# Attention fed by a second, channel-major load of x, with LayerNorm folded behind the q, k and v products

## The chip, the cores and the metric

The program runs on one core of a Trainium2 chip. A core has TensorE (PE: matrix products and transposes into PSUM), VectorE (DVE), ScalarE (ACT), GpSimd (POOL) and SyncE (SP, which here only issues transfers). The engines run their own instruction streams in order and wait for each other through semaphores. The metric is the device time of the whole program in microseconds (us); lower is better.

## The reference, cut to what matters

Four convolution-style stages run over x of shape (2, 192, 112, 112). The change touches only the attention half of the first one, a window transformer over 8 x 8 tokens with 8 heads of 24 channels:

```python
h = _layernorm(xw, ln1_g, ln1_b)                 # xw: (windows, 64, 192)
qkv = (h @ qkv_w).reshape(-1, N, 3, nh, hd)
q, k, v = (qkv[:, :, 0], qkv[:, :, 1], qkv[:, :, 2])
attn = softmax(einsum('bnhd,bmhd->bhnm', q, k) * scale, axis=-1)
o = einsum('bhnm,bmhd->bnhd', attn, v).reshape(-1, N, C)
a = o @ proj_w + proj_b + xw
```

The MLP on `a`, an edge filter stage, a 7 x 7 block with GRN and a merged 13 x 13 depthwise convolution follow. Their code is the same in both kernels.

## The kernel before, in words

A block is 128 tokens, that is two windows; there are NB = 196 blocks and 98 pairs of blocks. `attention` writes its result for all blocks to X in SBUF and takes the first 951 us of the program. Every engine runs one fully unrolled loop over steps t = 0 to 204. In step t it works on several blocks at once, each at another stage: `t.back(k)` is block t - k. The order of the code inside `body` is the order on the engine, and a wait that is not met holds up everything behind it on that engine.

What happens to a block before the change, with its line numbers:

- SP loads 128 x 192 numbers of x, tokens on partitions, into one of 12 slots (L352). DVE takes mean and variance (L440, L446). POOL forms the reciprocal deviation for a pair (L403, L407) and writes the normalized xn (L414).
- PE turns xn so that channels lie on partitions (L553, L554). ACT and DVE split the turned values into a rounded part and a rest (hi and lo; L513, L514 on ACT, L467, L468 on DVE), once for each pair.
- PE forms v for each block (L631: five products of 192 columns), and q and k directly in channel-major form, with 24 channels spread over 32 rows (L658: per block ten products of 256 columns, the columns being the tokens of the pair).
- ACT copies v into a block-diagonal form (L535) and q, k out of PSUM with a bias (L543).
- PE forms the scores (L647, 16 small products), DVE takes the row maximum and subtracts it (L479, L483), ACT takes the exponential (L505), PE turns the probabilities (L619), DVE or ACT copies them (L474 on odd blocks, L526 on even ones).
- PE multiplies by v (L593), DVE divides by the row sum (L451, L455), PE turns the result (L603), ACT copies it (L520), PE projects it (L611, L612), and DVE adds the residual x into X (L462).

PSUM has 8 banks of 512 numbers per partition. The scores use the first 128 columns of banks 0 to 3. The projection's result `psPJ` lies in bank 1 and the turned attention output `psOT` in bank 2, behind the scores. The code never lets PE write one part of a bank while DVE reads another, so PE waits before L603 until DVE has subtracted the maximum from scores formed earlier:

```python
pe.wait_ge(q["shifted"], b.upto(3))
```

Here b is block t - 8, so that wait asks for the scores of block t - 6, which DVE handles in its step t - 1. Line numbers of rows below that were taken from the trace are those of this kernel.

Of the kernel before, what the change touches and what calls it, by code (L numbers as in the profile page):

```python
# [14 lines left out]
ALU = mybir.AluOpType  # L15
# [3 lines left out]
C = 192  # L19
KC = 2  # L20
# [268 lines left out]
def attention(nc, a, d, X, PS, expanded, stack):  # L289
    s = Scope(nc, "att", stack)  # L290
    XR = 12
    QK, W = 4 * 128, 4 * 128 + C
# [16 lines left out]
    hb = s.sb("hb", [128, 2, 256], F32R)
    qk = s.sb("qk", [128, 2, 4, 256])  # L310
    vbd = s.sb("vbd", [128, 4, 2, 4, 2, HD + 1])
    mx = s.sb("mx", [128, 2, NH])
    p = s.sb("p", [128, 3, 512])
# [4 lines left out]
    raw = p[:, :, :].rearrange("p a b -> p (a b)")[:, 0:2 * W].rearrange("p (s w) -> p s w", s=2)  # L318

    psS = PS[:, 0:4, 0:128]  # L320
    psPV = PS[:, 6, 192:392]
# [3 lines left out]
    psQK = [PS[:, 5, 256 * i:256 * i + 256] for i in range(2)]  # L325
    psV = PS[:, 6, 0:C]
    psT = PS[:, 7, :]
    psB = PS[:, 5, 0:4]
    psVB = PS[0:CH, 5, 8:8 + KC]
    psPB = PS[96:97, 6, 0:C]  # L330

    wloaded, ready, loaded = s.sem("wloaded"), s.sem("ready"), s.sems("loaded", 4)
    names = ("cleared", "bias", "bias_kept", "pbias", "weights", "high", "split",
             "stats", "aggr", "var_ok", "rstd", "xn_ready", "xt", "h_high", "h_ready", "qk", "qk_ready", "v", "v_ready",
             "scores", "max", "shifted", "probs", "pt", "pt_ready", "pv", "recip", "o_ready", "ot", "ot_ready",
             "proj", "resid")
    q = {x: s.sem(x) for x in names}
    LOADS = 3 + 3 + 6 + 1 + 1
    READY = 4 + 4 * 2
    HEAD, LAG = 28, 9  # L340
    taps = Taps(nc, a, d, X, s)

    with nc.Block() as block:
        @block.sync
        def _(sp):
            def body(t):
                freed = at_hand(sp, t.n - XR + 1)
                if t.reached(4):
                    sp.wait_ge(q["stats"], t.n - 3)
                if t.reached(XR):  # L350
                    sp.wait_ge(q["resid"], freed)
                sp.dma_start(x[:, t.buf(XR), :], d["x"][bass.ds(t.n, 1)].rearrange("o p c -> (o p) c")).then_inc(loaded[t.buf(4)], 16)  # L352

            for j in range(4):
                body(Step(0, j, 2 * NB))
            w = a["L0_conv_qkv_w"]
            sp.wait_ge(q["cleared"], 1)
            for at_, (lo, hi), slot in (((0, 128), (0, 128), 0), ((0, 64), (128, 192), 1), ((64, 128), (128, 192), 1)):
                sp.dma_start(raw[at_[0]:at_[1], slot, 0:QK].rearrange("p (h e) -> p h e", e=32)[:, :, 0:HD],
                             w[lo:hi, 0:2 * C].rearrange("p (h e) -> p h e", e=HD)).then_inc(wloaded, 16)  # L360
                sp.dma_start(raw[at_[0]:at_[1], slot, QK:W], w[lo:hi, 2 * C:3 * C]).then_inc(wloaded, 16)
# [3 lines left out]
            sp.dma_start(pbrow[96:97, :], a["L0_conv_proj_b"].partition_broadcast(1)).then_inc(wloaded, 16)  # L365

# [11 lines left out]
        def _(pool):  # L378
            nc.gpsimd.memset(p[:, :, :], 0.0).then_inc(q["cleared"], 1)
            nc.gpsimd.memset(mhalf[:, :], -0.5).then_inc(ready, 1)  # L380
            nc.gpsimd.memset(vbd[:, :, :, :, :, :], 0.0).then_inc(ready, 1)
            pool.wait_ge(q["cleared"], 1)
            pool.wait_ge(ready, 2)
            nc.gpsimd.memset(ot[96:97, :, 0, :], 1.0).then_inc(ready, 1)
            pool.wait_ge(ready, 3)
            nc.gpsimd.memset(ident[:, :], 0.0).then_inc(q["cleared"], 1)
            pool.wait_ge(q["cleared"], 2)
            nc.gpsimd.affine_select(out=ident[:, :], in_=ident[:, :], compare_op=ALU.not_equal, fill=1.0, base=0,
                                    pattern=[[-1, 128]], channel_multiplier=1).then_inc(ready, 1)

            def body(t):
# [5 lines left out]
                if u.n == 5:  # L397
                    taps.deviation(pool)
                both = slice(t.buf(4) - 1, t.buf(4) + 1)
                reached = at_hand(pool, t.n + 1)  # L400
                pool.wait_ge(ready, READY)
                pool.wait_ge(q["aggr"], reached)
                nc.gpsimd.tensor_scalar(ve[:, :], mv[:, both, 1], 1e-5, None, ALU.add).then_inc(q["var_ok"], 1)  # L403
                pool.wait_ge(q["var_ok"], u.n + 1)
                if t.reached(2):
                    pool.wait_ge(q["xn_ready"], t.n - 1)
                nc.gpsimd.tensor_tensor(rs[:, :], ve[:, :], mhalf[:, :], ALU.pow).then_inc(q["rstd"], 1)  # L407
                reached, freed = at_hand(pool, u.n + 1), at_hand(pool, u.n)
                pool.wait_ge(ready, READY)
                if u.reached(1):  # L410
                    pool.wait_ge(q["xt"], freed)
                pool.wait_ge(q["rstd"], reached)
                for i in range(2):
                    nc.gpsimd.tensor_scalar(xn[:, i, :], x[:, t.buf(XR) - 1 + i, :], mv[:, t.buf(4) - 1 + i, 0:1], rs[:, i:i + 1],  # L414
                                            ALU.subtract, ALU.mult).then_inc(q["xn_ready"], 1)
# [3 lines left out]
        def _(dve):  # L419
            dve.wait_ge(ready, 4)  # L420
# [3 lines left out]

            def weights():
                dve.wait_ge(wloaded, 16 * LOADS)
                split_weights(nc, dve, q["high"], (raw[:, 0, :], raw[:, 1, :]), (gb[:, 0, 0:1], gb[:, 0, 1:2]),
                              (wa[0][:, :], wb[0][:, :]), (wa[1][:, :], wb[1][:, :])).then_inc(q["split"], 1)
                dve.wait_ge(q["bias"], 1)
                nc.vector.tensor_copy(qbias[:, :], psB).then_inc(q["weights"], 1)  # L430
                nc.vector.tensor_copy(vbias[:, :], psVB).then_inc(q["bias_kept"], 1)
                dve.wait_ge(q["pbias"], 1)
                nc.vector.tensor_tensor(wp[96:97, 0, :], psPB, pbrow[96:97, :], ALU.add).then_inc(q["weights"], 1)
                dve.wait_ge(q["split"], 1)

            def body(t):
                b = t
                if b.inside(NB):
                    dve.wait_ge(loaded[b.buf(4)], 16 * (b.turn(4) + 1))
                    nc.vector.bn_stats(out=st[:, b.buf(2), :], in_=x[:, b.buf(XR), :]).then_inc(q["stats"], 1)  # L440
                    if b.reached(4):
                        dve.wait_ge(q["xn_ready"], b.n - 3)
                    reached = at_hand(dve, b.n + 1)
                    dve.wait_ge(ready, READY)
                    dve.wait_ge(q["stats"], reached)
                    nc.vector.bn_aggr(out=mv[:, b.buf(4), :], in_=st[:, b.buf(2), :]).then_inc(q["aggr"], 1)  # L446
                b = t.back(7)
# [9 lines left out]
                b = t.back(9)  # L457
                if b.inside(NB):
                    if b.n == taps.FIRST:
                        taps.all_stored(dve)  # L460
                    dve.wait_ge(q["proj"], b.n + 1)
                    nc.vector.tensor_tensor(at(X, b.n), psPJ, x[:, b.buf(XR), :], ALU.add).then_inc(q["resid"], 1)  # L462
                b = t.back(2)
                if b.inside(NB) and b.j % 2 == 0:
                    u = b.pair()
                    dve.wait_ge(q["h_high"], u.n + 1)
# [3 lines left out]
                if b.inside(NB) and b.j % 2 == 1:  # L470
                    dve.wait_ge(q["pt"], b.n + 1)
                    if b.reached(2):
                        dve.wait_ge(q["pv"], b.n - 1)
# [1412 lines left out]
```

## Time and profile before

| | us |
|---|---|
| Median of 3 runs | 3505.97 (3504.12 to 3508.14) |
| Profiled execution, span from first to last instruction | 3511.0 |
| PE busy | 3360.7 (96%) |
| DVE busy | 2622.2 (75%) |
| ACT busy | 1975.1 (56%) |
| POOL busy | 1131.0 (32%) |

The profiled execution is known by its span only; it is 5.0 us (0.14%) above the median. Busy times overlap, so they don't add up to the span. Durations of PE products overlap as well: a product starts while the one before it is still draining, so the cost of a product in a row of products is read from start to start and not from its duration.

### The profile page before, as it was taken

The page shows a single profiled execution, that of the slowest core. Times are in us where ns is not written, and L with a number is a line of the kernel's source. Part 1 is how long each engine was busy: PE and PEld are TensorE (multiplying, and loading weights), DVE is VectorE, ACT ScalarE, POOL GpSimd, SP SyncE. Part 2 cuts the span into 40 slices and gives each one's busy share as a digit, 9 for nine tenths or more (in the row PEclk, how much of TensorE's full clock was granted, in tenths as well). Part 3 has the DMA queues.
Part 4 walks back from the last instruction along what each step waited for, and adds up shares of the span by engine and source line. Part 5 has one row for each costly group of instructions (what it writes and reads, how often), then busy time and mean ns, then how long its engine had stood idle before and what let it go on. Part 6 is the DMA issues. An engine that isn't in the chain of part 4 may idle for free. (4 is left out here: it accounts for less than half of the span.)

```text
span 3511.0 us, 87129 instructions
## 1 busy us (share of the span) xinstructions
PE 3360.7 (96%) x31876; PEld 3244.3 (92%) x31876; DVE 2622.2 (75%) x6359; ACT 1975.1 (56%) x5704; POOL 1131.0 (32%) x1954
## 2 busy tenths in 40 slices
PE   7999999999799999999978869999999899999999
PEld 6888888889699999999978869989999899999999
DVE  5777777777556767676769989988999788875554
ACT  4666666666444444444436656768999655532222
POOL 3333333333244444444413310004444466640000
PEclk9999999999999999999989989999999999999999
DMA  1466677720101111111157866745555688877775
GB/s 36 126 192 194 198 236 236 237 80 24 30 22 51 52 50 53 49 53 49 54 144 243 265 205 186 199 145 158 166 166 166 198 233 235 236 227 227 226 224 175
DMA packets 447566, 530.71 MB, mean 151 GB/s; under 512 B 78245, under 2 KB 306730, under 8 KB 447146
## 3 DMA queue, kind: packets, MB, share of 16 engines
q1 hardware_dynamic: 421802, 505.86, 48.4%
q10 hardware_dynamic: 25344, 19.27, 1.7%
q8 instruction: 260, 4.26, 0.5%
q14 instruction: 160, 1.31, 0.1%
HBM read 379.62 MB, written 258.67 MB: 182 GB/s over the span
## 5 line engine op out<-in xcount | busy, mean ns | idle before, releaser
L1461 PE MATMUL PS<-dw_grid,dw_mats 128*128 128x196 f32 (+1 forms) x3840 | 626.4, 327 | 34.2 <-DVE dw_mats L1393 34.2
L1461 PEld LDWEIGHTS PS<-dw_grid,dw_mats 128*128 128x128 f32 x3840 | 625.6, 192 | 34.7 <-issue 34.6
L1276 PE MATMUL PS<-mlp_w,mlp_hid 128*128 128x192 f32 x2352 | 414.4, 326 | 0.5 <-ACT mlp_hid L813 0.5
L1389 DVE COPY dw_grid<-X 32x392 f32<-32x392 f32 (+1 forms) x480 | 290.2, 604 | 163.7 <-PE PS L1461 149.5
L1276 PEld LDWEIGHTS PS<-mlp_w,mlp_hid 128*128 128x128 f32 x2352 | 378.6, 190 | 0.8 <-ACT mlp_hid L813 0.8
L1816 PE MATMUL PS<-grn_gain,down_hi 128*128 128x384 f32 x1176 | 353.5, 362 | 11.0 <-POOL X_low L1769 11.0
L813 ACT ACTIVATE mlp_hid<-PS,mlp_b 128x256 f32<-128x256 f32 x588 | 246.9, 471 | 113.3 <-PE PS L804 113.3
L1769 POOL TENSOR_TENSOR X_low<-X,down_hi 128x128 fp32r<-128x128 f32 x196 | 216.1, 1103 | 146.3 <-ACT down_hi L1779 146.3
L535 ACT ACTIVATE att_vbd<-PS 64x96 f32<-64x96 f32 x784 | 194.4, 248 | 110.3 <-PE PS L631 103.5
L1127 POOL COPY X<-mlp_x 128x192 f32<-128x192 f32 x196 | 111.5, 569 | 435.5 <-DVE mlp_x L1203 435.2
L1428 ACT ACTIVATE dw_res<-PS,dw_brow 128x196 f32<-128x196 f32 x192 | 81.5, 425 | 298.7 <-PE PS L1461 298.7
L543 ACT ACTIVATE att_qk<-PS,att_qbias 128x256 f32<-128x256 f32 x392 | 164.7, 471 | 150.0 <-PE PS L658 150.0
L1817 PE MATMUL PS<-grn_gain,down_low 128*128 128x192 f32 x980 | 247.5, 253 | 0.0
L1203 DVE TENSOR_TENSOR mlp_x<-PS,X 128x192 f32<-128x192 f32 x196 | 70.1, 358 | 223.2 <-PE PS L1276 142.8
L1816 PEld LDWEIGHTS PS<-grn_gain,down_hi 128*128 128x128 f32 x1176 | 223.0, 190 | 11.1 <-issue 11.1
L813 ACT ACTIVATE hid_hid<-PS,hidw_b 128x256 f32<-128x256 f32 x490 | 201.0, 471 | 36.6 <-PE PS L804 36.1
L403 POOL TENSOR_SCALAR att_ve<-att_mv 128x2 f32<-128x2 f32 x98 | 22.5, 230 | 591.2 <-DVE att_mv L446 591.2
L414 POOL TENSOR_SCALAR att_xn<-att_x,att_mv,att_rs 128x192 f32<-128x192 f32 x196 | 197.7, 1017 | 20.1 <-POOL att_rs L407 20.1
L1057 PE MATMUL PS<-sobel_wf,sobel_edge 128*128 128x192 f32 x1176 | 199.8, 330 | 0.0
L1788 DVE TENSOR_TENSOR down_low<-down_hid,down_hi 128x640 fp32r<-128x640 f32 x196 | 162.2, 828 | 45.6 <-ACT down_hi L1779 45.0
L1057 PEld LDWEIGHTS PS<-sobel_wf,sobel_edge 128*128 128x128 f32 x1176 | 194.0, 193 | 0.0
L479 DVE TENSOR_REDUCE att_mx<-PS 128x8 f32<-128x512 f32 x196 | 135.6, 692 | 74.1 <-PE PS L647 74.1
(247 smaller groups left out, 10223.5 us busy)
## 6 DMA issues: line engine op xcount, KB each, us to landing
scratch_hid<-hid_hid SPq DMA_DIRECT2D x196, 320.0 KB, 3.4
down_hid<-scratch_hid SPq DMA_DIRECT2D x196, 320.0 KB, 3.7
scratch_wide<-scratch_taps SPq DMA_DIRECT2D x64, 960.0 KB
dw_raw<-scratch_wide SPq DMA_DIRECT2D x96, 640.0 KB, 4.4
scratch_wide<-scratch_taps SPq DMA_DIRECT2D x64, 768.0 KB
dw_raw<-scratch_wide SPq DMA_DIRECT2D x96, 512.0 KB, 3.7
scratch_u<-mlp_u SPq DMA_DIRECT2D x56, 378.0 KB, 3.0
att_x<-in_x SPq DMA_DIRECT2D x196, 96.0 KB, 2.0
```

The lines of the kernel that those rows point to most:

```text
L414: nc.gpsimd.tensor_scalar(xn[:, i, :], x[:, t.buf(XR) - 1 + i, :], mv[:, t.buf(4) - 1 + i, 0:1], rs[:, i:i + 1], ALU.subtract, ALU.mult).t ...
L535: last = nc.scalar.activation(vbd[64 * e:64 * e + 64, b.buf(4), w, :, e, 0:HD], src, ACT.Identity)
L543: nc.scalar.activation(qk[:, u.buf(2), ch, :], psQK[i], ACT.Identity, bias=qbias[:, ch:ch + 1]).then_inc(q["qk_ready"], 1)
L813: last = nc.scalar.activation(place(m), self.psU[i][:, e * 256:(e + 1) * 256], ACT.Gelu, bias=self.b1[:, m:m + 1])
L1057: last = nc.tensor.matmul(self.psF(t, j), self.edge[:, t.buf(2), k, j, :], self.wf[:, k, :], start=False, stop=(k == self.KT - 1 and (j % ...
L1276: last = nc.tensor.matmul(psD[i], hid[:, p.buf(2), m, i * 128:(i + 1) * 128], w2[:, m, :], start=(m == 0), stop=(m == MC - 1))
L1389: last = nc.vector.tensor_copy(dst, src)
L1461: last = nc.tensor.matmul(dst[:, :, ys, :], m, src, start=(i == 0), stop=(i == len(steps) - 1))
L1769: nc.gpsimd.tensor_tensor(X_low[b.n][:, :], kept(b), as_f32(hi[:, b.buf(HR), KEPT, :]), ALU.subtract).then_inc(q["low_kept"], 1)
L1788: nc.vector.tensor_tensor(low[:, b.buf(R)], hid[:, b.buf(R)], as_f32(hi[:, b.buf(HR), 0:KEPT, :]), ALU.subtract).then_inc(q["low"], 1)
L1816: nc.tensor.matmul(both, hi[:, b.buf(HR), m, :], g.gain[img][:, m, :, :].rearrange("p e c -> p (e c)"), start=(m == 0), stop=False)
L1817: last = nc.tensor.matmul(ps(b, 0), rest, g.gain[img][:, m, 0, :], start=False, stop=False)
```

## The change

- The host passes x a second time as `xt`, with channels on partitions, 256 tokens (a pair of blocks) in a row. SP loads it in two transfers per pair into a ring of three (`TR`).
- xn, its two POOL passes and its four turns per pair on PE are gone. POOL copies `xt` into the rounded part (`ha[0]`, `hb[0:64]`); DVE subtracts for the rest, now from SBUF.
- The LayerNorm mean is removed from the weights once (`average`, `psMean`, `centred`). The reciprocal deviation is applied after the products.
- q, k and v of a block come from one compact product of 576 columns in two halves of 288: L599 into `psA` and L605 into `psB`, five products each, tokens on partitions.
- DVE multiplies the q and k part by the deviation, adds a bias row and spreads 24 channels over 32 (`rows`; L484 for 288 columns, L487 for 96). PE then turns `rows` with four transposes (L640), and ACT copies the turned q and k (one pass of 512 columns in place of two of 256). ACT applies the deviation to v in its four copies.
- The copy of the turned probabilities is on ACT for every block; the DVE copy L474 is gone.
- Stages move: scores are formed one step earlier (t - 4, before t - 5), and so are all later steps. The residual add stays at t - 9 and is now the first thing in a DVE step.
- The preparation of weights comes ahead of the first statistics and has more rounds between PE and DVE.

```diff
@@ DVE @@
+                b = t.back(AHEAD + 6)
+                if b.inside(NB):
...
+                    dve.wait_ge(q["proj"], b.n + 1)
+                    nc.vector.tensor_tensor(at(X, b.n), psPJ, x[:, b.buf(XR), :], ALU.add).then_inc(q["resid"], 1)
...
+                b = t.back(AHEAD)
+                if b.inside(NB):
+                    scale = rs[:, b.buf(4):b.buf(4) + 1]
+                    dve.wait_ge(q["half_a"], b.n + 1)
...
+                    nc.vector.scalar_tensor_tensor(rows[:, b.buf(2), 0:12, 0:HD], psA.rearrange("p (h c) -> p h c", c=HD), scale,
+                                                   qkbias[:, 0:HALF].rearrange("p (h c) -> p h c", c=HD), ALU.mult, ALU.add).then_inc(q["a_kept"], 1)
+                    dve.wait_ge(q["half_b"], b.n + 1)
...
+                b = t.back(2)
+                if b.inside(NB) and b.j % 2 == 0:
+                    u = b.pair()
+                    dve.wait_ge(q["h_high"], 2 * u.n + 2)
+                    nc.vector.tensor_tensor(ha[1][:, u.buf(2), :], xt[:, u.buf(TR), 0:256], as_f32(ha[0][:, u.buf(2), :]), ALU.subtract)
+                    nc.vector.tensor_tensor(hb[64:128, u.buf(2), :], xt[0:64, u.buf(TR), 256:512], as_f32(hb[0:64, u.buf(2), :]), ALU.subtract).then_inc(q["h_ready"], 1)
+                b = t.back(AHEAD + 1)
+                if b.inside(NB):
+                    dve.wait_ge(q["scores"], b.n + 1)
...
@@ PE @@
+                b = t.back(AHEAD)
...
+                    for j, (h, w) in enumerate(terms):
+                        last = nc.tensor.matmul(psA, h, w[:, 0:HALF], start=(j == 0), stop=(j == 4))
...
+                    for j, (h, w) in enumerate(terms):
+                        last = nc.tensor.matmul(psB, h, w[:, HALF:W], start=(j == 0), stop=(j == 4))
...
+                b = t.back(AHEAD + 4)
                 if b.inside(NB):
+                    pe.wait_ge(q["o_ready"], b.n + 1)
+                    pe.wait_ge(q["shifted"], b.upto(4))
```

The instruction order of PE, before, from the product with v (L593) to the first v product of the next block (L631), with the semaphores that each waits for:

```order
L593 MATMUL PS<-att_vbd,att_pt 64x50 [waits att_o_ready,att_v_ready,att_pt_ready]
L593 MATMUL PS<-att_vbd,att_pt 64x50 x7
L603 MATMUL PS<-att_ident,att_o 96x128 [waits att_shifted,att_ot_ready,att_o_ready]
L603 MATMUL PS<-att_ident,att_o 96x128
L611 MATMUL PS<-att_wp,att_ot 128x192 [waits att_shifted,att_resid,att_ot_ready]
L612 MATMUL PS<-att_wp,att_ot 128x192
L619 MATMUL PS<-att_ident,att_p 128x128 [waits att_pt_ready,att_probs]
L619 MATMUL PS<-att_ident,att_p 128x128 x3
L631 MATMUL PS<-att_wa_hi,att_ha_hi 128x192 [waits att_o_ready,att_v_ready,att_h_ready]
```

After the change, one whole block on PE from the scores (L620) to the projection (L665, L666); the ten 288-column products of the next block follow directly:

```order
L620 MATMUL PS<-att_qk 64x64 [waits att_ot_ready,att_resid,att_shifted,att_qk_ready]
L620 MATMUL PS<-att_qk 64x64 x15
L631 MATMUL PS<-att_vbd,att_pt 64x50 [waits att_a_kept,att_o_ready,att_v_ready,att_pt_ready]
L631 MATMUL PS<-att_vbd,att_pt 64x50 x7
L640 MATMUL PS<-att_ident,att_rows 128x128 [waits att_qk_ready,att_b_kept]
L640 MATMUL PS<-att_ident,att_rows 128x128 x3
L648 MATMUL PS<-att_ident,att_p 128x128 [waits att_pt_ready,att_probs]
L648 MATMUL PS<-att_ident,att_p 128x128 x3
L657 MATMUL PS<-att_ident,att_o 96x128 [waits att_ot_ready,att_shifted,att_o_ready]
L657 MATMUL PS<-att_ident,att_o 96x128
L665 MATMUL PS<-att_wp,att_ot 128x192 [waits att_resid,att_shifted,att_ot_ready]
L666 MATMUL PS<-att_wp,att_ot 128x192
```

The turn of the attention output (L603, now L657) waited for `shifted` with ten 256-column products and the next PE step in between; it now asks for the block whose scores (L620) stand seven rows above it, and L640 and L648 stand between.

The order of DVE, before, in a step with an even t, from the statistics to the subtraction of the maximum:

```order
L440 BN_STATS att_st<-att_x 128x6 [waits att_loaded2]
L446 BN_AGGR att_mv<-att_st 128x2 [waits att_stats,att_ready,att_xn_ready]
L451 RECIPROCAL att_ri<-PS 128x8 [waits att_pv]
L455 TENSOR_TENSOR att_o<-PS,att_ri 128x4x2x24 [waits att_ot,att_recip]
L462 TENSOR_TENSOR X<-PS,att_x 128x192 [waits att_proj]
L467 TENSOR_TENSOR att_ha_lo<-PS,att_ha_hi 128x256 [waits att_h_high]
L468 TENSOR_TENSOR att_hb<-PS,att_hb 64x256
L479 TENSOR_REDUCE att_mx<-PS 128x8 [waits att_scores]
L483 TENSOR_TENSOR att_p<-PS,att_mx 128x512 [waits att_pt,att_max]
```

After the change, the same kind of step:

```order
L467 TENSOR_TENSOR X<-PS,att_x 128x192 [waits att_proj]
L471 BN_STATS att_st<-att_x 128x6 [waits att_loaded2]
L476 BN_AGGR att_mv<-att_st 128x2 [waits att_stats,att_ready,att_var_ok]
L484 SCALAR_TENSOR_TENSOR att_rows<-PS,att_rs,att_qkbias 128x12x24 [waits att_turned,att_rstd,att_half_a]
L487 SCALAR_TENSOR_TENSOR att_rows<-PS,att_rs,att_qkbias 128x4x24 [waits att_half_b]
L493 TENSOR_TENSOR att_ha_lo<-att_xt,att_ha_hi 128x256 [waits att_h_high]
L494 TENSOR_TENSOR att_hb<-att_xt,att_hb 64x256
L499 TENSOR_REDUCE att_mx<-PS 128x8 [waits att_scores]
L503 TENSOR_TENSOR att_p<-PS,att_mx 128x512 [waits att_pt,att_max]
L509 RECIPROCAL att_ri<-PS 128x8 [waits att_pv]
L513 TENSOR_TENSOR att_o<-PS,att_ri 128x4x2x24 [waits att_ot,att_recip]
```

The residual add (L467) moved to the front; the two spreading passes (L484, L487) now stand ahead of the low parts (L493, L494), the maximum (L499) and the subtraction (L503); the copy of the probabilities left the odd steps.

## Rows read from the trace of the kernel before

**Rows 1.** Windows view: us; busy of PE, PEld, DVE, ACT, POOL; granted clock; DMA share; GB/s
```profile
200.00:400.00 200.00, 199.68 (x3231) 179.28 (x3229) 147.60 (x368) 135.62 (x409) 63.24 (x87) 1.00 0.60 193
...
936.00:951.00 15.00, 10.48 (x158) 8.23 (x158) 8.37 (x20) 4.23 (x10) 0.00 (x0) 1.00 0.01 2
```

**Rows 2.** Timeline of PE, two blocks: start us, duration us, then the group
```profile
505.01 0.42 PE L603 MATMUL PS<-att_ident,att_o 128*96 128x128 f32 x2
...
505.93 0.60 PE L619 MATMUL PS<-att_ident,att_p 128*128 128x128 f32 x4
506.28 0.33 PE L631 MATMUL PS<-att_wa_hi,att_ha_hi 128*128 128x192 f32 x1
...
506.79 0.27 PE L631 MATMUL PS<-att_wb_lo,att_hb 128*128 128x192 f32 x1
506.99 0.49 PE L647 MATMUL PS<-att_qk 24*64 24x64 f32 x32
507.41 0.38 PE L658 MATMUL PS<-att_ha_hi,att_wa_hi 128*128 128x256 f32 x1
507.63 0.28 PE L658 MATMUL PS<-att_ha_hi,att_wa_lo 128*128 128x256 f32 x1
...
508.57 0.28 PE L658 MATMUL PS<-att_hb,att_wb_lo 128*128 128x256 f32 x1
508.78 0.67 PE L593 MATMUL PS<-att_vbd,att_pt 128*64 128x50 f32 x16
509.39 0.42 PE L603 MATMUL PS<-att_ident,att_o 128*96 128x128 f32 x2
```

**Rows 3.** Timeline of DVE over the same pair of blocks
```profile
501.24 0.36 DVE L462 TENSOR_TENSOR X<-PS,att_x 128x192 f32<-128x192 f32 x1 [0.40 <-PE PS L612]
...
506.12 0.36 DVE L462 TENSOR_TENSOR X<-PS,att_x 128x192 f32<-128x192 f32 x1 [0.40 <-PE PS L612]
506.40 0.41 DVE L467 TENSOR_TENSOR att_ha_lo<-PS,att_ha_hi 128x256 fp32r<-128x256 f32 x1
506.83 0.42 DVE L468 TENSOR_TENSOR att_hb<-PS,att_hb 64x256 fp32r<-64x256 f32 x1
507.60 0.69 DVE L479 TENSOR_REDUCE att_mx<-PS 128x8 f32<-128x512 f32 x1 [0.36 <-PE PS L647]
508.33 0.69 DVE L483 TENSOR_TENSOR att_p<-PS,att_mx 128x512 f32<-128x512 f32 x1
508.94 0.35 DVE L440 BATCH_NORM_STATS2 att_st<-att_x 128x6 f32<-128x192 f32 x1
...
509.52 0.19 DVE L451 RECIPROCAL att_ri<-PS 128x8 f32<-128x8 f32 x1
...
510.50 0.36 DVE L462 TENSOR_TENSOR X<-PS,att_x 128x192 f32<-128x192 f32 x1 [0.40 <-PE PS L612]
```

**Rows 4.** Timeline of PE as attention drains, idle time before it in brackets
```profile
939.80 0.40 PE L603 MATMUL PS<-att_ident,att_o 128*96 128x128 f32 x2 [0.87 <-DVE att_p L483]
```

**Rows 5.** Timeline of DVE as attention drains
```profile
938.96 0.69 DVE L483 TENSOR_TENSOR att_p<-PS,att_mx 128x512 f32<-128x512 f32 x1
```

**Rows 6.** Timeline of PE in the down projection, lines 1816 and 1817 in turn
```profile
2800.14 0.36 PE L1816 MATMUL PS<-grn_gain,down_hi 128*128 128x384 f32 x1
...
2800.43 0.36 PE L1816 MATMUL PS<-grn_gain,down_hi 128*128 128x384 f32 x1
```

**Rows 7.** Timeline of PE at the start of the program
```profile
13.26 0.58 PE L562 MATMUL PS<-att_gb,att_p 128*128 128x1 f32 x2 [1.59 <-DMA att_pbrow<-in_L_conv_proj_b]
...
19.38 1.44 PE L571 MATMUL PS<-att_wp,att_vbias 96*1 96x192 f32 x4 [0.32 <-DVE att_vbias L431]
22.92 0.50 PE L631 MATMUL PS<-att_wa_hi,att_ha_hi 128*128 128x192 f32 x1 [2.11 <-DVE att_hb L468]
...
32.18 0.52 PE L647 MATMUL PS<-att_qk 24*64 24x64 f32 x32
```

**Rows 8.** The tile att_x from 150 to 760 us: landing of its transfers
```profile
DMA to landing us min/median/max: 1.8/2.0/4.3
```

More of the change, by code:

```diff
@@ L324, in attention @@
     psPT = PS[:, 4, :]
[L325 to L335, printed above, removed]
+    psA = PS[:, 5, 0:HALF]
+    psPV = PS[:, 5, HALF:HALF + 200]
+    psB = PS[:, 6, 0:HALF]
+    psV = PS[:, 6, QK - HALF:HALF]
+    psQT = PS[:, 7, :]
+    psMean = [PS[:, i, 0:HALF] for i in range(2)]
+    psVB = PS[0:CH, 7, 0:KC]
+    psPB = PS[96:97, 4, 0:C]
+    wloaded, ready, loaded, tloaded = s.sem("wloaded"), s.sem("ready"), s.sems("loaded", 4), s.sems("tloaded", TR)
+    names = ("cleared", "wide", "bias", "bias_kept", "pbias", "gained", "mean", "centred", "high", "split", "weights",
+             "stats", "aggr", "var_ok", "rstd", "h_high", "h_ready", "half_a", "half_b", "a_kept", "b_kept", "v_ready",
+             "turned", "qk_ready", "scores", "max", "shifted", "probs", "pt", "pt_ready", "pv", "recip", "o_ready", "ot", "ot_ready",
              "proj", "resid")
     q = {x: s.sem(x) for x in names}
-    LOADS = 3 + 3 + 6 + 1 + 1
-    READY = 4 + 4 * 2
-    HEAD, LAG = 28, 9
+    LOADS = 3 + 6 + 1 + 1
+    READY = 6 + 4 * 2
+    HEAD, LAG = 28, AHEAD + 6
     taps = Taps(nc, a, d, X, s)
@@ L365, in _ @@
             sp.dma_start(pbrow[96:97, :], a["L0_conv_proj_b"].partition_broadcast(1)).then_inc(wloaded, 16)
+            for j in range(4):
+                body(Step(0, j, 2 * NB))
             taps.load(sp)
@@ L625, in body @@
                     if b.reached(1):
[L626 to L633 removed]
+                        pe.wait_ge(q["ot_ready"], b.n)
@@ L634, in body @@
+                    for k in range(KC):
+                        last = nc.tensor.transpose(psOT[:, k * 128:(k + 1) * 128], o[:, b.buf(2), k * CH:(k + 1) * CH], ident[:, :])
+                    last.then_inc(q["ot"], 1)
+                b = t.back(AHEAD + 5)
                 if b.inside(NB):
-                    u, half = b.pair(), b.j % 2
-                    pe.wait_ge(q["qk_ready"], u.n * 4 + 4)
+                    pe.wait_ge(q["ot_ready"], b.n + 1)
+                    pe.wait_ge(q["shifted"], b.upto(5))
@@ L637, in body @@
                     if b.reached(1):
-                        pe.wait_ge(q["shifted"], b.n)
-                    if b.reached(4):
-                        pe.wait_ge(q["resid"], b.n - 3)
-                    if b.reached(3):
-                        pe.wait_ge(q["ot_ready"], b.n - 2)
-                    for e in range(2):
-                        for w in range(2):
-                            for hh in range(4):
-                                rows = qk[32 * hh:32 * hh + HD, u.buf(2), :, 128 * half + 64 * w:128 * half + 64 * w + 64]
-                                last = nc.tensor.matmul(psS[64 * w:64 * w + 64, hh, 64 * e:64 * e + 64], rows[:, e, :], rows[:, 2 + e, :], start=True, stop=True)
@@ L648, in body @@
-                    last.then_inc(q["scores"], 1)
-                b = t.back(3)
-                if b.inside(NB):
-                    u, half = b.pair(), b.j % 2
-                    parts = terms(u, slice(0, 256))
-                    if half or u.reached(1):
-                        pe.wait_ge(q["qk_ready"], u.n * 4 + 2 * half)
-                    for i in range(2):
-                        ch = 2 * half + i
-                        for j, (hc, wc) in enumerate(parts):
-                            last = nc.tensor.matmul(psQK[i], wc[:, ch * 128:ch * 128 + 128], hc, start=(j == 0), stop=(j == 4))
-                    last.then_inc(q["qk"], 1)
+                        pe.wait_ge(q["resid"], b.n)
```

347 lines of the change are left out of this document (172 added, 175 removed).

## The prediction

> **What bounds the kernel now.** The change stays inside attention, so I read that stretch, not the chain that ended last (it lies in the last convolution). The windows view comes first [rows 1]: from 200 to 400 us PE is busy 199.68 of 200 us, at a granted clock of 1.00, while DVE is busy 74%, ACT 68% and POOL 32%. The timeline of PE is next, read from start to start because products overlap [rows 2]. It has no gap, so here PE itself sets the pace. The residual add L462 starts at 501.24 and again, two blocks later, at 510.50 [rows 3]: 9.26 us for a pair, 4.63 per block. The timeline of DVE shows waits of 0.35 to 0.40 for PE, so DVE follows PE and has room. The question is then what PE saves, and whether the others still get out of its way.
>
> **What PE saves.** Per block the ten 256-column products, the five of 192 and half of the pair's four turns of xn go; ten products of 288 columns and four transposes of `rows` come. Products of 256 columns start (508.57 - 507.63) / 8 = 0.1175 us apart [rows 2], which is 0.107 for 256 columns at 2.4 GHz and 0.011 on top. In the down projection one product of 384 columns and one of 192 take 2800.43 - 2800.14 = 0.29 together [rows 6], 0.145 on average for 288. So one of 288 costs between 0.120 (its columns alone) and 0.145; I take 0.130, near the row with equal widths. With 0.05 more for the first of a group and the step of 0.20 that stands between the last product and the scores (506.79 to 506.99), the ten take 9 x 0.130 + 0.05 + 0.20 = 1.42. Then come the scores 0.42 (506.99 to 507.41), the product with v 0.61 (508.78 to 509.39), two groups of four transposes at 0.35 (505.93 to 506.28), and turn plus projection 0.92 (505.01 to 505.93). PE's own work is 1.42 + 0.42 + 0.61 + 0.70 + 0.92 = 4.07 per block, 0.56 less than now. Were nothing else late, that would be 0.56 x 188 full blocks = 105 us.
>
> The Trainium skill, page "TensorE: Matmul & The Clock Gate", section "Wait — 56ns, not 53.3ns?", has warm products start N / 2.4 GHz plus about 2.5 ns apart: an estimate of 0.1225 us for 288 columns. By it the ten would be 0.07 shorter and the result 13 us lower. It gives 0.109 for 256 columns, where the trace has 0.1175, so I keep the row.
>
> **What is late next.** The instruction order shows it. L657, the turn of the attention output, waits for `shifted` of the block whose scores PE formed in this same step. Before the change a whole DVE step and 1.37 us of q and k products lay between. Now PE has only the product with v and two groups of transposes there, 0.61 + 0.70 = 1.31 us, while DVE needs the maximum and the subtraction, one behind the other. Behind L657 on PE stand the projection and all products of the next block, and for the projection the next DVE step waits. This closes a ring, which I put together with P = 0 at the start of the block's first product.
>
> Odd step: scores start at 1.42. The maximum starts 0.61 after them (506.99 to 507.60 in rows 2 and 3), the subtraction 0.73 later (507.60 to 508.33) and lasts 0.69 [rows 3]. How long PE then needs is seen as attention drains, where the same wait binds already [rows 4, 5]: the subtraction ends at 938.96 + 0.69 = 939.65 and L603 starts at 939.80, 0.15 later. Then turn and projection, 0.92. Sum 1.42 + 0.61 + 0.73 + 0.69 + 0.15 + 0.92 = 4.52.
>
> Even step: before the maximum DVE also has the low parts. The second half of the products ends 0.09 after scores start (1.42 - 0.20 + 0.29 = 1.51) and the small spreading pass L487 starts some 0.04 later, at 1.55. That pass has 96 columns; rows bound it by the reciprocal of 8 at 0.19 and the add of 192 at 0.36 [rows 3], I take 0.26, and the next may start 0.08 before its end as after L462 (0.36 long, next after 0.28): 0.18. The low parts take 0.43 (506.40 to 506.83) and 0.42 or a little more, say 0.45; reading SBUF in place of PSUM I count at no gain. The maximum starts at 1.55 + 0.18 + 0.43 + 0.45 = 2.61 instead of 2.03, and the step takes 4.52 + 0.58 = 5.10.
>
> The pair takes 9.62, or 4.81 per block, against 4.63: +0.18 x 188 = +33 us.
>
> **Edits that I count at nothing, and their cover.** The big spreading pass L484 (288 columns, about 0.46) lies in the ring only if it is later than the second half's end: the residual add starts 0.19 into the block (505.93 to 506.12), statistics 0.28 after it, L484 0.58 later (508.94 to 509.52), so at 1.05, and is over at 1.51. It just fits; each tenth more costs 0.1 per block. ACT: it loses two 256-column copies per block and the splitting, and gains one 512-column copy and every copy of probabilities; its exponential starts when the subtraction ends and its last copy is over about half a microsecond into the next block, while the next v copies are due at 1.9. POOL: two copies of at most 256 columns replace two passes for xn, early by a whole step. SP issues two more transfers a pair; x lands in 2.0 us, at most 4.3 [rows 8], and is asked for three steps ahead (14 us), while DMA is at 0.60 [rows 1]; 96 KB more a block hides.
>
> **The start.** The weights no longer wait behind four x loads and a clearing, but need more rounds: DVE and PE alternate through bias, gain, mean, centring and split. PE adds eight 288-column products of plain fp32, two passes each. From L571, four passes of 192 columns in 1.44 [rows 7], that is 0.54 a pass, 8.6 us, less half of the present bias work; weights come some 5 us earlier than 13.26, and DVE adds about 4. First product near 26.4 where it is 22.92 now. But scores of block 0 follow one step sooner and without POOL's pass in between; I get about 33 where they start at 32.18 now. I take +1 us, between -4 and +7. The end drains over the same nine steps: nothing.
>
> **Sum.** 3511.0 + 33 + 1 = 3545 for the profiled span. The timed runs lie 5.0 below it, so 3540 us.
>
> **The rivals.**
> 1. The low parts hide after all (DVE is ahead, or the SBUF source makes them short). Every step is then 4.52: -0.11 x 188 + 1 = -20 us, 3486. Against it: they stand ahead of L499 in the program, behind a pass that must wait for the second half. 7%.
> 2. PE stays the bound, 4.07 per block: -104 us, 3402. It needs `shifted` 0.45 us earlier in odd steps; the maximum and the subtraction alone are longer than the 1.31 us beside them. 4%.
> 3. The ring stands but its parts come out smaller: at 0.120 a product and with cheap passes a block is near 4.68, +10 us; a little less and it meets the present pace. 15% for a result within or near no change, 3490 to 3515.
> 4. More is late: at 0.145 a product and L484 over by a tenth, 4.81 + 0.14 + 0.10, so +79 us, 3586. 10%.
> 5. PE now stands still 0.5 to 1.0 us in each block, and its clock could fall to 1.2 GHz; at 1.2 GHz ten products take twice as long, some 1.2 us a block, +220 us. In the drain PE waits 0.87 us every block and the granted clock stays 1.00 [rows 1, 4]. 2%.
>
> **How the numbers follow.** The forecast has 62%, its own range 0.120 to 0.145 a product, the small pass and the start: 3515 to 3578. To leave out no more than 2 in 10 the lower end reaches into rival 3: 3500 to 3580. A difference of 0.2%, 7 us, is what can be told from no change. Slower: the forecast, rival 4, rival 5 and a part of rival 3, 0.78. Same: 0.10 from rival 3. Faster: rivals 1 and 2 and the rest, 0.12.
>
> **What would show it.** In the changed profile: PE busy below full in attention, its idle time before L657 and ended by DVE at L503, about 1.0 us in even steps and 0.45 in odd ones (PE gets there at 3.15, `shifted` at 4.18 and 3.60); the residual add L467 9.6 us apart for a pair; products of 288 columns 0.13 apart; the maximum waiting for L620 in odd steps and for nothing in even ones; the idle time before L467 near 0.8 us in odd steps. I am wrong if PE has no idle time before L657, if L484 waits or ends after 1.6 us, or if L499 starts at the same distance from the scores in both kinds of step.

## The result and the profile after

The changed kernel takes **3557.61 us** (median of 4 runs, 3555.36 to 3561.43); the kernel before, on the same chip, 3505.18 (4 runs, 3504.12 to 3508.14). The ratio is 1.0143 [1.0131, 1.0156]: slower, 17.6 us above the predicted 3540 and inside the range. The profiled spans are 3555.2 and 3511.0 us, 44.2 apart. The forecast was 34 on that scale.

Windows view of the changed kernel, columns as in [rows 1]:
```profile
200.00:400.00 200.00, 182.07 (x2954) 161.82 (x2953) 158.91 (x411) 136.94 (x330) 37.26 (x82) 1.00 0.64 207
```
PE is busy 182 of 200 us where it was busy 199.68 [rows 1]; its granted clock stays 1.00. DVE gained 11 us of work in 200, POOL lost 26.

Timeline of PE, changed kernel, an even step and the odd one behind it; it answers [rows 2]:
```profile
501.85 0.43 PE L599 MATMUL PS<-att_wa_hi,att_ha_hi 128*128 128x288 f32 x1
502.12 0.29 PE L599 MATMUL PS<-att_wa_lo,att_ha_hi 128*128 128x288 f32 x1
502.25 0.30 PE L599 MATMUL PS<-att_wa_hi,att_ha_lo 128*128 128x288 f32 x1
...
503.17 0.29 PE L605 MATMUL PS<-att_wb_lo,att_hb 128*128 128x288 f32 x1
503.40 0.49 PE L620 MATMUL PS<-att_qk 24*64 24x64 f32 x32
...
504.94 0.60 PE L648 MATMUL PS<-att_ident,att_p 128*128 128x128 f32 x4
506.39 0.40 PE L657 MATMUL PS<-att_ident,att_o 128*96 128x128 f32 x2 [0.84 <-issue]
...
507.14 0.43 PE L599 MATMUL PS<-att_wa_hi,att_ha_hi 128*128 128x288 f32 x1
...
508.69 0.49 PE L620 MATMUL PS<-att_qk 24*64 24x64 f32 x32
...
510.24 0.60 PE L648 MATMUL PS<-att_ident,att_p 128*128 128x128 f32 x4
510.82 0.40 PE L657 MATMUL PS<-att_ident,att_o 128*96 128x128 f32 x2
...
511.57 0.43 PE L599 MATMUL PS<-att_wa_hi,att_ha_hi 128*128 128x288 f32 x1
```
The new hole is before L657. The profile names no releaser for it ("issue"). In the timeline of DVE below the subtraction L503 ends at 505.60 + 0.69 = 506.29, and L657 starts 0.10 later. In the even step PE stands for 0.84 us, in the odd one it shows no idle time. Products of 288 columns start 0.13 apart. From first product to first product the even step takes 5.29, the odd one 4.43: 9.72 for a pair, where it was 9.26 [rows 3].

Timeline of DVE over the same steps; it answers [rows 3]:
```profile
503.07 0.52 DVE L484 SCALAR_TENSOR_TENSOR att_rows<-PS,att_rs,att_qkbias 128x288 f32<-128x288 f32 x1
503.51 0.32 DVE L487 SCALAR_TENSOR_TENSOR att_rows<-PS,att_rs,att_qkbias 128x96 f32<-128x96 f32 x1
503.74 0.57 DVE L493 TENSOR_TENSOR att_ha_lo<-att_xt,att_ha_hi 128x256 fp32r<-128x256 f32 x1
504.32 0.52 DVE L494 TENSOR_TENSOR att_hb<-att_xt,att_hb 64x256 fp32r<-64x256 f32 x1
504.87 0.69 DVE L499 TENSOR_REDUCE att_mx<-PS 128x8 f32<-128x512 f32 x1
505.60 0.69 DVE L503 TENSOR_TENSOR att_p<-PS,att_mx 128x512 f32<-128x512 f32 x1
...
509.30 0.69 DVE L499 TENSOR_REDUCE att_mx<-PS 128x8 f32<-128x512 f32 x1 [0.18 <-PE PS L620]
```
In the odd step the maximum L499 waits for the scores, in the even one for nothing: it comes when the low parts are through. They last 0.57 and 0.52 us, where they lasted 0.41 and 0.42 [rows 3]. The timeline of POOL has this beside them:
```profile
503.63 0.40 POOL L413 CAST att_ha_hi<-att_xt 128x256 fp32r<-128x256 f32 x1 [3.76 <-PE PS L605]
504.09 0.47 POOL L415 CAST att_hb<-att_xt 64x256 fp32r<-64x256 f32 x1
```
POOL's copies and DVE's low parts run at the same time in every pair.

At the start, timeline of PE, to lay beside [rows 7]:
```profile
27.41 0.58 PE L599 MATMUL PS<-att_wa_hi,att_ha_hi 128*128 128x288 f32 x1 [5.55 <-DVE att_hb L494]
...
33.42 0.37 PE L605 MATMUL PS<-att_wa_hi,att_ha_hi 128*128 128x288 f32 x1 [0.99 <-ACT att_vbd L536]
...
34.24 0.49 PE L620 MATMUL PS<-att_qk 24*64 24x64 f32 x32
```
The first product comes at 27.41 (22.92 before), the scores of block 0 at 34.24 (32.18 before). The first residual add is at 54.04 against 48.99, the last at 994.36 against 950.42. So 5.0 us are lost in filling the pipeline and 43.9 - 5.0 = 38.9 between the first and the last residual add, together all but 0.3 of the difference of the spans. Most of the 38.9 is steady pace: from the add of block 20 to that of block 186 it is 808.2 us instead of 769.6, 38.6 more. The 20 blocks before that take 3.0 more, and the last nine 2.7 less.

### The profile page after: what moved, and what is told of

Its sections match the earlier page's. It is cut to its first block and busy times, and to the rows that moved or that the text cites. A ratio compares the mean times of both kernels' runs of the same rounds, so it can differ in the third digit from the quotient of the medians.

```text
span 3555.2 us, 86842 instructions
## 1 busy us (share of the span) xinstructions
PE 3323.4 (93%) x31288; PEld 3198.8 (90%) x31288; DVE 2710.1 (76%) x6661; ACT 2007.2 (56%) x5410; POOL 1009.4 (28%) x1955
## 5 line engine op out<-in xcount | busy, mean ns | idle before, releaser
L536 ACT ACTIVATE att_vbd<-PS,att_rs 64x96 f32<-64x96 f32 x784 | 265.0, 338 | 252.0 <-DVE att_rows L487 244.6
L1776 POOL TENSOR_TENSOR X_low<-X,down_hi 128x128 fp32r<-128x128 f32 x196 | 208.9, 1066 | 152.9 <-ACT down_hi L1786 152.9
L1824 PEld LDWEIGHTS PS<-grn_gain,down_low 128*128 128x128 f32 x980 | 188.9, 193 | 0.0
L1259 ACT ACTIVATE mlp_strips<-PS 96x128 f32<-96x128 f32 x392 | 77.4, 291 | 175.7 <-PE PS L1300 175.7
L811 PE MATMUL PS<-mlp_ha_hi,mlp_wa_hi 128*128 128x256 f32 x588 | 175.2, 298 | 0.0
L467 DVE TENSOR_TENSOR X<-PS,att_x 128x192 f32<-128x192 f32 x196 | 70.1, 358 | 135.8 <-PE PS L666 132.2
```

The lines of the kernel that those rows point to most:

```text
L536: last = nc.scalar.activation(vbd[64 * e:64 * e + 64, b.buf(4), w, :, e, 0:HD], src, ACT.Identity, scale=rs[64 * w:64 * w + 64, b.buf(4):b ...
L811: last = nc.tensor.matmul(self.psU[i][:, e * 256:(e + 1) * 256], w[:, m], h, start=(j == 0), stop=(j == len(terms) - 1))
L1776: nc.gpsimd.tensor_tensor(X_low[b.n][:, :], kept(b), as_f32(hi[:, b.buf(HR), KEPT, :]), ALU.subtract).then_inc(q["low_kept"], 1)
L1824: last = nc.tensor.matmul(ps(b, 0), rest, g.gain[img][:, m, 0, :], start=False, stop=False)
```

## The experiments

The theory was the ring of the prediction: scores, maximum, subtraction, turn, projection, next products, with the low parts inserted in even steps. The rivals were that PE's own work sets the pace, that the spreading passes do, or that POOL does through its overlap with DVE. Each kernel was timed beside the kernel before on its own chip, whose median was 3510.49 us (9 runs) for low_late, pool_apart, twice_turned and interleaved, and 3512.34 (7 runs) for low_late_twice, not_spread, fixed_scale and early_start. Ratios are to that; 0.001 is 3.5 us. The kernel before alone thus differs by 5 to 7 us from its 3505.18 in the result, so the ratios are compared and not the microseconds.

**low_late: the low parts out of the ring.** They go to the end of DVE's odd step, behind everything that PE waits for.
```diff
-                b = t.back(2)
-                if b.inside(NB) and b.j % 2 == 0:
...
+                b = t
+                if b.inside(NB) and b.j % 2 == 1:
                     u = b.pair()
                     dve.wait_ge(q["h_high"], 2 * u.n + 2)
...
```


> The changed kernel with one move: DVE forms the low parts of a pair (L493, L494) at the end of the odd step before, behind the attention output, instead of ahead of the maximum in the even step. Same instructions, same count. Ring theory (PE waits at the turn of the attention output for the subtraction of this step; low parts lengthen that only because of their place): even steps fall from 5.29 to the 4.43 of odd steps, pair 9.72 to 8.86 us, 84 us less than the changed kernel, so about 3474 us and some 30 us faster than the kernel before. Rival, DVE simply has too much work per block: the work is the same, so no more than 10 us less. Rival, ACT or DMA is behind the even steps: no change.

Measured: 3482.43 us (3481.61 to 3484.29), ratio 0.9918 [0.9905, 0.9932]. That is 79 us (0.0225) below the changed kernel and faster than the kernel before too. Windows and timeline of PE:
```profile
200.00:400.00 200.00, 197.74 (x3229) 176.71 (x3229) 167.40 (x451) 148.85 (x358) 38.63 (x90) 1.00 0.71 224
```
```profile
500.10 0.43 PE L599 MATMUL PS<-att_wa_hi,att_ha_hi 128*128 128x288 f32 x1
...
504.54 0.43 PE L599 MATMUL PS<-att_wa_hi,att_ha_hi 128*128 128x288 f32 x1
...
506.08 0.49 PE L620 MATMUL PS<-att_qk 24*64 24x64 f32 x32
506.64 0.67 PE L631 MATMUL PS<-att_vbd,att_pt 128*64 128x50 f32 x16
...
507.74 0.60 PE L648 MATMUL PS<-att_ident,att_p 128*128 128x128 f32 x4
508.23 0.40 PE L657 MATMUL PS<-att_ident,att_o 128*96 128x128 f32 x2
...
508.98 0.43 PE L599 MATMUL PS<-att_wa_hi,att_ha_hi 128*128 128x288 f32 x1
```
Both steps now take 4.44 (500.10, 504.54, 508.98). PE is busy 197.74 of 200, the hole before L657 is gone. Timeline of DVE:
```profile
504.10 0.41 DVE L513 TENSOR_TENSOR att_ha_lo<-att_xt,att_ha_hi 128x256 fp32r<-128x256 f32 x1
504.52 0.42 DVE L514 TENSOR_TENSOR att_hb<-att_xt,att_hb 64x256 fp32r<-64x256 f32 x1
504.98 0.36 DVE L467 TENSOR_TENSOR X<-PS,att_x 128x192 f32<-128x192 f32 x1
```
The low parts are back at 0.41 and 0.42, with no copy of POOL beside them (its timeline has them at 506.32 and 506.78). The position of these two passes is what made the change slower; all else in it is a gain of some 28 us. The pace came as expected, 8.88 a pair for 8.86. That the time lies 8 us above the expected 3474 is mostly the 5 us by which the kernel before is slower here than in the result.

**pool_apart: the overlap with POOL alone.** POOL's copies wait until DVE has finished the low parts of the pair before. Nothing else moves.
```diff
+                if u.reached(1):
+                    pool.wait_ge(q["h_ready"], u.n)
                 nc.gpsimd.tensor_copy(ha[0][:, u.buf(2), :], xt[:, u.buf(TR), 0:256]).then_inc(q["h_high"], 1)
```


> The changed kernel, with POOL's two copies of a pair held until DVE has formed the low parts of the pair before, so that they no longer run at the same time. If DVE's low parts last 0.57 and 0.52 us (0.415 and 0.42 when alone) because POOL reads SBUF beside them: they fall to 0.42 each, even steps 0.25 us shorter, 94 x 0.25 = 23 us less, about 3534 us. If the longer duration comes from reading two operands out of SBUF: no change.

Measured: 3538.80 us (3532.23 to 3541.42), 1.0075 [1.0062, 1.0088], that is 0.0068 or 24 us less than the changed kernel. Timelines of DVE and of POOL:
```profile
507.23 0.41 DVE L495 TENSOR_TENSOR att_ha_lo<-att_xt,att_ha_hi 128x256 fp32r<-128x256 f32 x1
507.66 0.42 DVE L496 TENSOR_TENSOR att_hb<-att_xt,att_hb 64x256 fp32r<-64x256 f32 x1
508.11 0.69 DVE L501 TENSOR_REDUCE att_mx<-PS 128x8 f32<-128x512 f32 x1
```
```profile
508.24 0.40 POOL L415 CAST att_ha_hi<-att_xt 128x256 fp32r<-128x256 f32 x1 [4.87 <-DVE att_hb L496]
508.70 0.39 POOL L417 CAST att_hb<-att_xt 64x256 fp32r<-64x256 f32 x1
```
The passes are short again. From the start of the first to the maximum it is 508.11 - 507.23 = 0.88 instead of 504.87 - 503.74 = 1.13; 0.25 a pair, times 98 pairs, is 25 us. POOL's copies now run beside the maximum and the subtraction, which keep their 0.69 each. So this part of the loss is shown, and its size in the steady pace with it. The profiled attention as a whole gains less: its last residual add comes at 977.06, 17.3 earlier than the changed kernel's, because the first comes 1.3 later (55.31) and the pair of blocks 14 and 15 takes 15.99 where it took 13.05. Whether POOL's added wait is what costs these was not tried.

**twice_turned: PE's own work made longer.** The transposes of the probabilities are done twice.
```diff
-                    for hp in range(4):
+                    for hp in (0, 1, 2, 3, 0, 1, 2, 3):
```


> The changed kernel, with PE's four transposes of the probabilities done twice into the same place: 0.35 to 0.42 us more of PE work per block, right ahead of the wait. Ring theory: even steps have 0.8 us of idle PE time there and swallow it whole; odd steps are nearly without idle time (PE reaches the turn about 0.17 us early), so they grow by 0.2: 98 x 0.2 = 20 us more, at most 30. If PE's own work set the pace in both: 196 x 0.38 = 75 us more.

Measured: 3583.84 us (3582.37 to 3586.23), 1.0207 [1.0193, 1.0221], 0.0064 or 22 us more than the changed kernel. Timeline of PE:
```profile
501.17 0.40 PE L657 MATMUL PS<-att_ident,att_o 128*96 128x128 f32 x2 [0.41 <-issue]
...
505.02 1.04 PE L648 MATMUL PS<-att_ident,att_p 128*128 128x128 f32 x8
505.89 0.38 PE L657 MATMUL PS<-att_ident,att_o 128*96 128x128 f32 x2
```
The group now takes 505.89 - 505.02 = 0.87 instead of 0.49, 0.38 more, in all 196 blocks: 74 us of work, of which 22 reach the time by the ratios (27 by the pace, 0.28 a pair). In even steps the hole takes it in (0.84 becomes 0.41). So there PE doesn't set the pace. The odd step grows from 4.43 to 4.71 (0.28), so its cover was only 0.10: it is all but PE-bound, which the prediction had not seen.

**low_late_twice: the same with the low parts out of the ring.** The edit of twice_turned, made to low_late.

> low_late with PE's four transposes of the probabilities done twice, as in twice_turned. In low_late PE is busy 99% of the time, so the pace should be PE's own work again: 196 x 0.36 to 0.40 = 70 to 78 us more than low_late, where the same addition cost the changed kernel 22 us. Rival, the ring still holds every step of low_late: the addition is partly swallowed, 35 us or less.

Measured: 3530.83 us (3529.54 to 3533.7), 1.0058 [1.0041, 1.0074], 0.0140 or 49 us above low_late. That lies between what both theories expected. Windows:
```profile
200.00:400.00 200.00, 199.62 (x3247) 186.92 (x3246) 158.46 (x424) 141.02 (x340) 37.16 (x86) 1.00 0.68 212
```
PE is full, and its pair takes 9.41 (residual adds at 500.74 and 510.15 in its timeline). Less twice 0.38, that is 8.65, 4.33 per block, of PE's own. low_late runs at 8.88 a pair: it has 0.23 a pair of waits left, 0.11 of them before L631 (506.08 to 506.64 above, where it is 0.45 elsewhere) and 0.09 before L657 in the other step (0.58 from L648 to L657 where it is 0.49). The added 0.76 is then felt as 0.53, times 98 is 52 us. Neither theory was right by itself: low_late is within 3% of PE's limit, not at it.

**not_spread and fixed_scale: what the spreading passes cost.** The first writes `rows` densely, leaving out the spreading over 32 channels. The second leaves out the division of q and k by the deviation. One run each.
```diff
-                    nc.vector.scalar_tensor_tensor(rows[:, b.buf(2), 0:12, 0:HD], psA.rearrange("p (h c) -> p h c", c=HD), scale,
+                    nc.vector.scalar_tensor_tensor(rows[:, b.buf(2), 0:9, :].rearrange("p h c -> p (h c)"), psA, scale,
```
```diff
-                    scale = rs[:, b.buf(4):b.buf(4) + 1]
+                    scale = 1.0
```


> The changed kernel with the two passes behind the products (L484, L487) writing 288 and 96 numbers densely in place of 24 in every 32; the spreading to 32 is left out. If the write pattern makes them 0.52 and 0.32 us long: they fall to 0.46 and 0.26, as the adds of 192 and 512 columns out of PSUM would give. If it is the scale read from SBUF or the kind of instruction: they stay.

> The changed kernel with 1.0 as the scale of the two passes (L484, L487) in place of the deviation of each token; the LayerNorm division of q and k is left out. If reading a scale per partition costs the extra 0.06 us: 0.46 and 0.26. If not: 0.52 and 0.32 as before. The time of the program moves by less than 7 us in either case, since only the second of them is in the ring, and only in even steps.

Measured: 3555.89 and 3559.00 us, ratios 1.0124 and 1.0133 where the changed kernel has 1.0143. That is 7 and 3.5 us less, too little for single runs to show; in both traces the steady pair takes 9.73, as in the changed kernel. Groups by line, of not_spread and then of fixed_scale:
```profile
L484 DVE SCALAR_TENSOR_TENSOR att_rows<-PS,att_rs,att_qkbias 128x288 f32<-128x288 f32 x171 | 88.5, 518 | 0.9 <-issue 0.9
L487 DVE SCALAR_TENSOR_TENSOR att_rows<-PS,att_rs,att_qkbias 128x96 f32<-128x96 f32 x171 | 54.2, 317 | 0.0
```
```profile
L484 DVE SCALAR_TENSOR_TENSOR att_rows<-PS,att_qkbias 128x288 f32<-128x288 f32 x171 | 78.4, 458 | 0.9 <-issue 0.9
...
L487 DVE SCALAR_TENSOR_TENSOR att_rows<-PS,att_qkbias 128x96 f32<-128x96 f32 x171 | 44.1, 258 | 0.2 <-PE PS L605 0.2
```
The strided output costs nothing: 518 and 317 ns are those of the changed kernel. The scale that is read per partition costs 0.06 us in either pass. Yet the time did not fall with it. Timeline of DVE in an even step of fixed_scale, whose first product starts at 504.33:
```profile
505.55 0.46 DVE L484 SCALAR_TENSOR_TENSOR att_rows<-PS,att_qkbias 128x288 f32<-128x288 f32 x1
505.99 0.26 DVE L487 SCALAR_TENSOR_TENSOR att_rows<-PS,att_qkbias 128x96 f32<-128x96 f32 x1
506.16 0.63 DVE L493 TENSOR_TENSOR att_ha_lo<-att_xt,att_ha_hi 128x256 fp32r<-128x256 f32 x1
506.81 0.52 DVE L494 TENSOR_TENSOR att_hb<-att_xt,att_hb 64x256 fp32r<-64x256 f32 x1
```
L487 still starts 1.66 into the block, so the length of L484 is not in the ring. L493 starts 0.06 earlier after it but now lasts 0.63 instead of 0.57. The 0.06 is given back on the spot, and a pair still takes 9.73 (residual adds at 500.23 and 509.96). What holds the end of L493 is POOL's first copy beside it, here in the timeline of POOL:
```profile
506.12 0.40 POOL L413 CAST att_ha_hi<-att_xt 128x256 fp32r<-128x256 f32 x1 [3.76 <-PE PS L605]
```
L493 ends at 506.79, 0.27 after the copy's end at 506.52; in the changed kernel it ends at 504.31, 0.28 after the copy's end at 504.03. From 200 to 800 us, 59 of the 62 pairs of either kernel have this distance, 0.27 or 0.28. So in even steps the way from the last product to the maximum goes through POOL's copy, which the last product releases (it ends at 503.46, the copy starts at 503.63), and the length of L487 isn't in the ring either.

**interleaved: a further shortening that failed.** To low_late it adds: scores between the two halves of products, the small spreading pass between maximum and subtraction, and ACT's copy of the attention output ahead of that of the probabilities.
```diff
                     dve.wait_ge(q["scores"], b.n + 1)
...
+                c = t.back(AHEAD)
+                if c.inside(NB):
+                    dve.wait_ge(q["half_b"], c.n + 1)
...
+                if b.inside(NB):
                     dve.wait_ge(q["max"], b.n + 1)
```


> low_late and besides: PE forms the scores between the two halves of the next block's products, DVE does the small spreading pass between the maximum and the subtraction, and ACT copies the attention output ahead of the probabilities. The ring from scores to the turn then has 0.65 us more of PE work beside it, and PE's own 4.26 us per block should be the pace: 0.17 x 190 = 32 us less than low_late, about 3442 us. If PE waits 0.15 to 0.2 us ahead of the scores for ACT's copy of the attention output (bank 2), the gain over low_late is gone. Rival, low_late was already held by something outside this ring: no gain either, but with PE waiting elsewhere.

Measured: 3577.53 us (3576.55 to 3583.93), 1.0192 [1.0179, 1.0206]: a clear miss, slower than the changed kernel. The wait ahead of the scores, which by the expectation had only to reach 0.15 to 0.2 to cost the whole gain, is 0.42. Timeline of PE, then of ACT:
```profile
506.18 0.49 PE L617 MATMUL PS<-att_qk 24*64 24x64 f32 x32 [0.42 <-ACT att_ot L555]
```
```profile
502.99 1.39 ACT L539 ACTIVATE att_vbd<-PS,att_rs 64x96 f32<-64x96 f32 x4 [1.51 <-DVE att_rows L494]
...
505.56 0.36 ACT L555 ACTIVATE att_ot<-PS 96x256 f32<-96x256 f32 x1
```
ACT's v copies wait until DVE is through with the second half, which now comes later. The v copies and three more ACT passes stand in a row behind that wait, and the scores need the last of them. The ring has moved to ACT: from the end of L494 (502.96) v copies, copy of q and k, exponential, copy of the output, scores, second half, L494 again at 507.56, a step of 4.92. Which of the three edits does most of it was not tried apart.

**early_start: the start.** To low_late it adds: DVE runs its first three steps while it waits for the bias products, and ACT does one tiny activation at the beginning.
```diff
+                for j in range(3):
+                    body(Step(0, j, 2 * NB))
                 dve.wait_ge(q["bias"], 1)
...
+            nc.scalar.activation(warm[:, :], mhalf[:, 0:1], ACT.Identity)
```


> low_late with a changed start only: DVE does its first three steps (statistics, low parts of pair 0) while it waits for the bias products, and ACT runs one tiny activation before the loop, so that its table is loaded before the first v copy. The first 288-column product then follows the weights at once (in the changed kernel 2.6 us of DVE work lay between), and the 1.0 us wait of PE for ACT's first v copies goes: 3.5 us less than low_late, about 3479 us beside 3482; the first residual add shows it in the trace. Rival, the fill of the pipeline is held by its own latencies: the first residual add moves by less than 1 us.

Measured: 3482.31 us (3478.47 to 3485.6), 0.9916 [0.9901, 0.9931]. The first residual add, in the timelines of DVE of low_late and of early_start:
```profile
51.78 0.36 DVE L467 TENSOR_TENSOR X<-PS,att_x 128x192 f32<-128x192 f32 x1 [0.79 <-PE PS L666]
```
```profile
49.42 0.36 DVE L469 TENSOR_TENSOR X<-PS,att_x 128x192 f32<-128x192 f32 x1 [0.68 <-PE PS L670]
```
The pipeline fills 2.4 us sooner. The time shows no gain: 0.9916 and 0.9918 are the same, though 2.4 us would be below what is told apart. The traces say more. At block 6 the lead is 0.8 us (79.83 against 80.59), and at block 18 it is gone (143.62 against 143.41), so something behind the start held both kernels; what it was is not shown. The last residual add comes at 926.40, where low_late has 920.92.

## Why the prediction was right, and where it was off

The mechanism was right. PE was the bound, the change freed it, and the wait for `shifted` before L657 took its place, with the low parts inserted in even steps. That DVE's passes ahead of L503 set the even step is shown by low_late and pool_apart, and that PE's work doesn't by twice_turned. No run took the wait itself away. The ring, each step counted from its first product:

| term, us | predicted | measured |
|---|---|---|
| even: to the small spreading pass L487 | 1.55 | 1.66 |
| L487 to L493 | 0.18 | 0.23 |
| L493 to L494 | 0.43 | 0.58 |
| L494 to the maximum L499 | 0.45 | 0.55 |
| L499 to L503 | 0.73 | 0.73 |
| L503 to L657 | 0.84 | 0.79 |
| L657 to the next first product | 0.92 | 0.75 |
| even step | 5.10 | 5.29 |
| odd: to the scores | 1.42 | 1.55 |
| scores to L499 | 0.61 | 0.61 |
| odd step, with the last three above | 4.52 | 4.43 |

- **Low parts, mis-sized by 0.25.** "Reading SBUF in place of PSUM I count at no gain" was the wrong step: it was a loss. Two operands from SBUF beside POOL's copies cost 0.25 us a pair, 25 us in all (pool_apart). With the same two operands and no copy beside them the passes are as long as before, so it is the overlap that costs and not the source by itself. I had POOL's copies "early by a whole step" and counted that as cover. They are early, but that puts the copies of the next pair beside the low parts of this one (503.63 and 503.74). The Trainium skill, page "GPSIMD Engine Reference", section "1. Specifications", says that GpSimd's SBUF interfaces are shared with VectorE and that instructions with two SBUF inputs are in contention. The trace agrees (0.41 becomes 0.57), and the prediction should have weighed that rule, which spoke against this change.
- **Group borders.** The ten products cost 1.55 and not 1.42, turn and projection 0.75 and not 0.92. I had taken each group with whatever followed it in the rows of before. Where a product follows a group of transposes or the projection, its row begins early and its own distance to the next is 0.27 (501.85 to 502.12), not 0.13. In the ring the two errors nearly cancel, -0.04.
- **PE's own work, 4.07 predicted and 4.33 measured** (508.98 - 504.54 = 4.44 in low_late, less 0.11 of wait at L631): 1.54 to the scores, 0.45, 0.60, twice 0.49 for the transposes where I had 0.35, 0.75. So the predicted idle time of 0.45 in odd steps is not there: L648 to L657 takes 0.58 against 0.49, 0.09 of wait. Rival 2, at 3402, was never within reach.
- **The large spreading pass.** I named its end after 1.6 us as a sign of error, and it ends at 503.07 + 0.52 - 501.85 = 1.74. It starts 0.17 later than worked out, 0.15 of that because the residual add starts 0.34 into the block (502.19) and not 0.19. The conclusion stood all the same: L487 starts 0.05 after the last product ends (503.46), and shortening L484 by 0.06 didn't move it.
- **The small pass** lasts 0.32 and not 0.26; the difference is the per-partition scale. It cost nothing here, since POOL's copy held L493 anyway (fixed_scale).
- **Start:** +5.0 and not +1, inside the stated -4 to +7. The first product came 1.0 later than worked out, and PE waited 0.99 for ACT's v copies of block 0. From the scores of block 0 to the first residual add it is 54.04 - 34.24 = 19.8 us, where it was 48.99 - 32.18 = 16.8: 3 us that I left out altogether. I counted that the scores come one step sooner, and not what that does behind them. The projection, which stood ahead of the scores in a PE step, now stands at its end: four rounds of products lie between the scores of block 0 and its projection (they start at 35.74, 39.31, 44.29 and 48.47) where there were three (35.93, 40.35 and 44.78).
- **Rivals.** Rival 1 asked whether the low parts hide. They did not hide where they stood, but low_late shows that they can. Rivals 3 and 4 erred on the size of a product: 0.13 held. Rival 5, a lower clock, did not happen: 1.00 with PE idle for 9% of the time.
- **Sum:** 39 from the first to the last residual add where I had 33, 5 for the start where I had 1. The steady pace is a little worse than that looks: 0.46 a pair over my 94 pairs would be 43. The last nine blocks gave back 2.7, where I had put the drain at nothing.
- **From span to time.** "The timed runs lie 5.0 below it" took over a distance that belonged to one execution of the kernel before. The changed kernel's median lies 2.4 above its profiled span (3557.61 and 3555.2). So of the 17.6 us by which I was low, 10.2 lie in the span and 7.4 in this step.
- **Luck.** My even step was 0.19 too short and my odd one 0.09 too long, and in both a group of products put too low met a turn and projection put too high. That the total came within 17.6 us owes something to this. The ratio puts the change at about 50 us and the spans at 44, and the medians of the kernel before in three sets of runs are 3505, 3510 and 3512 us, so a few microseconds are no property of the change.

## What to carry to other kernels

When work is taken from the engine that is the bound, write down the ring of waits that closes next, and count every instruction that stands in it on each engine. Two passes of 0.4 us that belong to no one in a hurry turned a gain of 28 us into a loss of 50, and moving them behind the urgent ones turned it back. Take a group's cost from a place where the same kind of work precedes and follows it.

## What the hardware showed unexpectedly

- VectorE passes with two SBUF operands lengthen from 0.41 to 0.57 (or 0.63) and from 0.42 to 0.52 us beside a copy on GpSimd, and the copy from 0.39 to 0.47. Passes that read PSUM (maximum and subtraction beside the copies in pool_apart, 0.69 each) don't. The first of the VectorE passes ends 0.27 to 0.28 after the end of the copy beside it, whether it began 0.11 or 0.05 after the copy's start. So work saved ahead of such a pass is lost by a longer overlap (fixed_scale).
- A scale that is read per partition costs 0.06 us in a VectorE pass out of PSUM (518 and 458 ns, 317 and 258 ns). On ScalarE the v copies with such a scale take 338 ns, where copies without it took 248 in the kernel before. The Trainium skill, page "ScalarE: Activation LUTs", section "What ACT_TABLE_LOAD costs", has about 93 ns for each such operand; the difference of 90 agrees.
- A VectorE output that leaves out 8 of 32 elements costs the same as a dense one.
